# Own products two iterations later, tangent rows by way of DRAM, and VectorE's small chains interleaved

### What is the reference?

```python
# layer 0 (gated graph layer, D = 128)
x_norm = layernorm(x, g_in, b_in)
gate = hard one-hot of softmax(x_norm @ Wn + bn + gumbel(u))   # about half of the nodes
view2 = (adj * gate[:, None] * gate[None, :]) @ x_norm
g = sigmoid(concat(x_norm, view2) @ Wg + bg)
x1 = layernorm(x + layernorm(g * (x_norm @ W1 + b1) + (1 - g) * (view2 @ W2 + b2) + x, g_out, b_out))
# layer 1 (hyperbolic graph layer)
xt = logmap0(proj(mobius_add(proj(mobius_matvec(weight, x1)), hyp_bias)))   # tangent rows
h = relu-layer of expmap0 / logmap0 on (adj @ xt)
out = layernorm(x1 + h)
```

### What does the change do?

Own products come two iterations later (chunk c-9 in iteration c up to 14); chunks 6, 7 and 8 are all in iteration 15, and 9, 10 and 11 in 16, 17 and 18. For chunks 0 to 8 the tangent rows are stored to a DRAM scratch when written, and each own unit loads its half of them back into the free end of its slot in `A`, as the stationary operand. The ring of `XT` is now freed by the store. The last chunk's own product goes column half by column half instead of row block by row block, and the first half is taken when it is done. On VectorE the small chains (`curvature`, `square_norm`, `series`, `factor`) become generators kept in a list `aside`, and one step of each is issued between the steps of the large ones (`affine`, `fuse`) and after each `split_low`, instead of waiting for every step in place. Their algebra is shortened, and some places in the tables move.

```diff
-TAIL_OWN = 14
-OWN_AFTER = {7: 3, 12: 4}
+OWN_PLAN = {9: ((0, 2),), 10: ((1, 2),), 11: ((2, 2),), 12: ((3, 4),), 13: ((4, 2),), 14: ((5, 2),), 15: ((6, 0), (7, 0), (8, 0)),
+    16: ((9, 0),), 17: ((10, 0),), 18: ((11, 0),)}
+TAIL_WAIT = {15: 6, 16: 6, 17: 0, 18: 0}
+KEPT = 9
+STORE_BEFORE = 16
...
-DVE_TAIL = {"affine": 2.02, "m2m": 2.52, "stats2": 2.98, "q": 6.06, "curv0": 7.68, "nm2": 8.76, "fuse": 9,
-    "stats1": 15.48, "curv1": 17.12, "nm1": 17.4, "curv2": 17.54, "tc": 22.43, "k": 26.31, "beta": 31.25}
+DVE_TAIL = {"m2m": 2.2, "affine": 2.52, "q": 6.06, "curv": 7.68, "nm2": 8.76, "fuse": 9, "n8": 9.01,
+    "nm1": 17.4, "tc": 22.43, "k": 26.31, "beta": 31.25}
...
+                    q = k // 2
+                    if q < KEPT:
+                        sp.wait_ge(S["xt_stored"], 16 * (q + 1))
+                        sp.dma_start(A[:, n % RING, 2 * OWN:2 * OWN + 2 * P],
+                                     xt_dram[q * P:(q + 1) * P, k % 2 * 2 * P:(k % 2 + 1) * 2 * P]).then_inc(S[f"ld{n % RING}"], 16)
+
+            def store_xt(q):
+                sp.wait_ge(S["h"], q + 1)
+                wait_n(sp, "xt_stored", 16 * q)
+                sp.dma_start(xt_dram[q * P:(q + 1) * P, :], XT[:, q % 3, :]).then_inc(S["xt_stored"], 16)
...
             for c in range(2, LAST_C + 1):
                 front, late, back = rows_at(c)
+                done = rows_at(c - 1)[2] if c > 2 else None
+                if done is not None and done < KEPT and c < 15:
+                    store_xt(done)
                 for n, unit in enumerate(UNITS):
                     if unit[1] == c and unit[0] == "own":
+                        if c == 15 and unit[2] == STORE_BEFORE:
+                            store_xt(KEPT - 1)
                         load_a(n)
...
+            def pause(ins):
+                mark = link.mark(ins)
+                yield
+                dve.wait_ge(S["dve_link"], mark)
+            aside = []
+            def advance():
+                for part in list(aside):
+                    if next(part, aside) is aside:
+                        aside.remove(part)
+            def finish():
+                while aside:
+                    advance()
+            def main(part):
+                for _ in part:
+                    advance()
...
                 v.tensor_tensor(low(m), loaded(m), high(m).bitcast(F32),
                                 ALU.subtract).then_inc(S["lo"], 1)
+                advance()
...
+            def curvature(back):
...
+                v.scalar_tensor_tensor(out=r["rsc"], in0=r["th"], scalar=MAX_NORM, in1=r["minv"], op0=ALU.min, op1=ALU.mult)
+                yield from pause(v.tensor_scalar(r["tq"], r["th"], MAX_NORM, None, ALU.min))
+                v.tensor_tensor(r["x2"], r["tq"], r["tq"], ALU.mult)
+                yield from pause(v.scalar_tensor_tensor(out=r["w"], in0=r["rsc"], scalar=2.0, in1=PXY[:, back % 2, :], op0=ALU.mult, op1=ALU.mult))
+                v.scalar_tensor_tensor(out=r["den"], in0=r["x2"], scalar=y2[:, 0:1], in1=r["w"], op0=ALU.mult, op1=ALU.add)
+                v.tensor_tensor(r["sum"], r["x2"], r["w"], ALU.add)
+                v.tensor_scalar(r["b"], r["x2"], -1.0, 1.0, ALU.mult, ALU.add)
+                yield from pause(v.scalar_tensor_tensor(out=r["ra"], in0=r["w"], scalar=y21[:, 0:1], in1=r["rsc"], op0=ALU.add, op1=ALU.mult))
+                yield from pause(v.tensor_scalar(r["den"], r["den"], 1.0, MIN_NORM, ALU.add, ALU.max))
+                yield from pause(v.reciprocal(r["den"], r["den"]))
+                v.scalar_tensor_tensor(out=pair["n"][:, BLK:], in0=r["sum"], scalar=y2[:, 0:1], in1=r["den"], op0=ALU.add, op1=ALU.mult)
+                v.tensor_tensor(r["ra"], r["ra"], r["den"], ALU.mult)
+                yield from pause(v.tensor_tensor(r["b"], r["b"], r["den"], ALU.mult))
...
+            def factor(c, p8, back):
+                dve.wait_ge(S["lns"], CURVED[c])
+                yield from pause(v.tensor_tensor(p8["la"], p8["la"], p8["lb"], ALU.subtract))
+                yield from pause(v.tensor_tensor(p8["la"], p8["la"], p8["far"], ALU.mult))
+                yield from pause(v.tensor_tensor(p8["k"], p8["la"], p8["near"], ALU.add))
+                if back is not None:
+                    v.tensor_tensor(r["alpha"], r["ra"], pair["k"][:, BLK:], ALU.mult)
+                    v.tensor_tensor(r["beta"], r["b"], pair["k"][:, BLK:], ALU.mult).then_inc(S["alphabeta"], 1)
...
+                if event == "n8" and some:
+                    finish()
+                    v.tensor_scalar(p8["n"], p8["n"], MIN_NORM2, None, ALU.max).then_inc(S["n8"], 1)
...
                 if event == "beta" and back is not None:
+                    finish()
                     if back >= 3:
-                        dve.wait_ge(S["used"], OWN_DONE[back - 3])
+                        dve.wait_ge(S["xt_stored"], 16 * (back - 2))
...
                 if event == "take":
-                    dve.wait_ge(S["used"], 2 * NT)
+                    dve.wait_ge(S["used"], 2 * NT - 2 + 2 * o)
...
                 if kind == "own":
                     q, t = k // 2, k % 2 * 2 + h
-                    pe.wait_ge(S["h"], q + 1)
+                    if q >= KEPT:
+                        pe.wait_ge(S["h"], q + 1)
...
+                    if q == NCH - 1:
+                        if t == 1:
+                            wait_loaded(pe, n + 1)
+                        i, first = t // 2, t % 2 * 2
+                        for tile in (first, first + 1):
+                            at = (2 * n - k % 2 * 2 + tile)
+                            last = p.matmul(PS[:, 2 + i, 0:OW], XT[:, q % 3, blk(tile)], loaded(at)[:, i * OW:(i + 1) * OW],
+                                            start=False, stop=tile == BLK - 1)
+                        last.then_inc(S["used"], 1)
+                        return
+                    rows = A[:, n % RING, 2 * OWN + h * P:2 * OWN + (h + 1) * P] if q < KEPT else XT[:, q % 3, blk(t)]
```

More of the change, by code:

```diff
@@ L76 @@
 SERIES_BELOW2 = 0.0025
-DVE_FIRST = {"m2m": -2.17, "affine": -0.77, "q": 1.24, "stats2": 2.38, "curv0": 3.59, "curv1": 6.59,
-    "nm2": 10.49, "fuse": 11, "stats1": 11.01, "curv2": 11.36, "nm1": 12.62, "tc": 20.89, "k": 24.2, "beta": 26.3}
+DVE_FIRST = {"m2m": -2.17, "affine": 0.25, "q": 1.24, "curv": 3.59, "nm2": 10.49, "fuse": 11, "n8": 11.01,
+    "nm1": 12.62, "tc": 20.89, "k": 24.2, "beta": 26.3}
 ACT_FIRST = {"mx": -2.51, "tq": 3.85, "tanh": 11.79, "x1": 12.28, "x1t": 16.33, "y1": 19.15, "ln": 24.2, "scale": 26.2}
@@ L102, in chunk_at @@
     return c - SHIFT if SHIFT <= c <= nch + SHIFT - 1 else None
-def own_at(c, nch):
-    return chunk_at(c - 3, nch)
 def work(nch):
@@ L124, in work @@
         mine, coming = coming[:share.get(c, 0)], coming[share.get(c, 0):]
[L125 to L130, removed]
+        for q, after in reversed(OWN_PLAN.get(c, ())):
+            mine[after:after] = [("own", c, 2 * q + i) for i in (0, 1)]
+        wait = TAIL_WAIT.get(c, 0)
         steps += [None] * wait
@@ L159, in build @@
     LAST = {g: max(IN_GROUP[g]) for g in range(len(GROUPS))}
-    OWN_DONE = {t[2] // 2: 2 * n + 2 for n, t in enumerate(UNITS) if t[0] == "own" and t[2] % 2}
     GATED = {f: i + 1 for i, f in enumerate(GATE_ORDER)}
@@ L174, in build, with parts @@
     LOADS = {}
+    def parts(kind, g, k):
+        return BLK // len(GROUPS[g]) if kind == "selected" else 2 if kind == "own" and k // 2 < KEPT else 1
     for n, t in enumerate(UNITS):
         same = [UNITS[i] for i in range(n % RING, n + 1, RING) if (UNITS[i][0] == "selected") == (t[0] == "selected")]
-        LOADS[n] = sum(BLK // len(GROUPS[g]) if kind == "selected" else 1 for kind, g, k in same)
+        LOADS[n] = sum(parts(*unit) for unit in same)
     with ExitStack() as ctx:
@@ L229, in build @@
         NHALF = sb("NHALF", [P, 2 * BLK])
+        LIMITS = sb("LIMITS", [P, 2 * BLK])
         B3 = sb("B3", [P, 3 * P])[:, :]
@@ L268, in build @@
             "v1", "rs1", "nm1", "v2", "rs2", "nm2", "sq",
-            "m2m", "minv", "t", "q", "th", "tq", "rsc", "x2", "w", "uu", "a", "b", "den", "num", "ax", "bw",
-            "bb", "rk", "ra", "alpha", "beta")}
+            "m2m", "minv", "mk", "q", "th", "tq", "rsc", "x2", "w", "sum", "b", "den", "ra", "alpha", "beta")}
         M2 = sb("M2", [P, 2, BLK])
         PXY = sb("PXY", [P, 2, BLK])
-        pair = {n: sb("p_" + n, [P, 2 * BLK]) for n in ("n", "inv", "t", "tc", "ser", "la", "lb", "k")}
+        pair = {n: sb("p_" + n, [P, 2 * BLK]) for n in ("n", "inv", "t", "tc", "ser", "near", "far", "la", "lb", "k")}
         SR = sb("SR", [P, 2, 2 * OB])
@@ L277, in build @@
         y2 = sb("y2", [P, 1])
+        y21 = sb("y21", [P, 1])
         hbs = sb("hbs", [P, 5])
@@ L285, in build @@
         xg_dram = nc.dram_tensor("xg_scratch", [1 + N, P], F32).ap()
+        xt_dram = nc.dram_tensor("xt_scratch", [NCH * P, CW], F32).ap()
         x1_dram = nc.dram_tensor("x1_scratch", [NCH * P, CW], F32).ap()
```

(140 more changed lines are left out.)

5 lines of the change are left out of this document (3 added, 2 removed).

### What did one profiled run look like?

The page is one execution under the profiler, slowest core; times in us unless marked ns, Lnnn a source line. Parts: engine busy times, 40 slices in busy tenths (PEclk is TensorE's granted clock), DMA queues, the critical chain, the costliest instruction groups (busy, mean ns, idle before and its releaser), DMA issues.

```text
span 534.3 us, 6340 instructions; the slowest of 8 cores (525.1 to 534.3 us)
## 1 busy us (share of the span) xinstructions
PE 445.8 (83%) x1695; PEld 288.5 (54%) x1695; DVE 365.0 (68%) x1399; ACT 287.7 (54%) x613; POOL 271.1 (51%) x256
## 2 busy tenths in 40 slices
PE   7778999988889598979999988989998789772960
PEld 3555644456558456646666665557665457451630
DVE  3699980046569547697878787589676678587545
ACT  5778630045467242757386738365655556457632
POOL 4313006678537716844763847467845886123202
PEclk9555999999999979987999999989999999988795
DMA  7699899999999996898895879977985865473000
GB/s 201 197 306 340 243 303 273 289 310 330 340 334 274 302 310 209 219 266 233 238 302 206 250 241 275 294 235 240 309 285 126 290 169 201 118 276 118 2 1 29
DMA packets 40060, 126.68 MB, mean 237 GB/s; under 512 B 5201, under 2 KB 13442, under 8 KB 35154
## 3 DMA queue, kind: packets, MB, share of 16 engines
q0 software_dynamic: 17344, 73.74, 43.0%
q1 hardware_dynamic: 20450, 48.62, 31.9%
q10 hardware_dynamic: 2224, 3.83, 1.9%
HBM read 118.94 MB, written 7.23 MB: 236 GB/s over the span
## 4 chain that ended last, share of the span: by engine, by line
PE 31%; DVE 28%; DMA 13%; POOL 11%; issue 7%; ACT 7%; ACTq 1%; SPq 0%; DVEq 0%; POOLq 0%
DMA A<-in_wide_dram,NODE 7%; PE PS L1349 6%; PE PS L1356 5%; POOL A L617 5%; DMA A<-in_panels_dram,NODE 5%; PE PS L1319 5%; DVE AL L1007 4%; DVE BS L918 3%; PE PS L1277 2%; POOL XGF L622 2%; PE PS L1279 2%; PE PS L1281 2%; ACT AH L791 2%; PE PS L1406 2%; PE PS L1407 2%
## 5 line engine op out<-in xcount | busy, mean ns | idle before, releaser
L1007 DVE TENSOR_TENSOR AL<-A,AH 128x1024 fp32r<-128x1024 f32 x94 | 112.3, 1222 | 44.6 <-ACT AH L791 41.9
L791 ACT ACTIVATE AH<-A 128x1024 fp32r<-128x1024 f32 x94 | 95.1, 1047 | 47.9 <-DMA A<-in_wide_dram,NODE 37.0
L617 POOL DMA_INDIRECT A<-in_panels_dram,NODE x72 | 83.9, 1166 | 45.2 <-PE PS L1349 21.5
L1277 PE MATMUL PS<-AH,XGH 128*128 128x512 f32 x188 | 71.5, 456 | 29.4 <-DVE AL L1007 26.1
L1349 PE MATMUL PS<-A,XGF 128*128 128x512 f32 x152 | 70.3, 597 | 0.6 <-issue 0.6
L1319 PE MATMUL PS<-A,XT 128*128 128x384 f32 x192 | 65.9, 493 | 1.5 <-DVE XT L1165 1.5
L1277 PEld LDWEIGHTS PS<-AH,XGH 128*128 128x128 f32 x188 | 35.1, 198 | 53.8 <-DVE AL L1007 40.9
L1281 PE MATMUL PS<-AH,XGL 128*128 128x512 f32 x188 | 62.4, 408 | 0.0
L1279 PE MATMUL PS<-AL,XGH 128*128 128x512 f32 x188 | 62.4, 408 | 0.0
L677 POOL TENSOR_TENSOR r_rs<-r_v,NHALF 128x4 f32<-128x4 f32 x24 | 28.9, 1204 | 57.5 <-DVE r_v L924 57.5
L1319 PEld LDWEIGHTS PS<-A,XT 128*128 128x128 f32 x192 | 36.4, 194 | 25.3 <-issue 4.4
(11 more groups left out here) (241 smaller groups left out, 807.7 us busy)
## 6 DMA issues: line engine op xcount, KB each, us to landing
A<-in_near_dram SPq DMA_DIRECT2D x24, 768.0 KB
A<-in_dense_dram SPq DMA_DIRECT2D x12, 1024.0 KB
xg_scratch<-PICK SPq DMA_DIRECT2D x12, 256.0 KB
GB<-gate_scratch SPq DMA_DIRECT2D x12, 256.0 KB
XNT<-xnt_scratch SPq DMA_DIRECT2D x12, 256.0 KB
XR<-in_x_dram SPq DMA_DIRECT2D x12, 256.0 KB
XALL<-in_x_dram SPq DMA_DIRECT2D x2, 1024.0 KB, 10.4
A<-in_panels_dram,NODE POOLq DMA_INDIRECT x72
```

The costliest lines, as they stand in the source:

```text
L617: return pool.indirect_dma_start(out=out, out_offset=None, in_=source, in_offset=rows, element_offset=offset)
L791: a.activation(high(m), loaded(m), ACT.Copy).then_inc(S["hi"], 1)
L1007: v.tensor_tensor(low(m), loaded(m), high(m).bitcast(F32), ALU.subtract).then_inc(S["lo"], 1)
L1277: p.matmul(acc, hi, high(m)[:, cols], start=start, stop=False)
```

### How fast was the old version?

| what | value |
|---|---|
| median of 3 runs | 539.64 us (538.19 to 540.29) |
| the profiled execution's own time; span of its slowest core | 536.16 us; 534.3 us |
| PE, DVE, ACT, POOL busy | 83%, 68%, 54%, 51% of the span |
| granted TensorE clock, the eight cores | 0.906 to 0.917 of full speed |
| chain that ended last | PE 31%, DVE 28%, DMA 13%, POOL 11%, issue 7%, ACT 7% |
| own products, PE (line 1319) | 65.9 us in 192 records, one matmul showing as two |

### Did it help?

The kernel now needs 2.6% more time.

The changed kernel takes 553.05 us (median of four runs, 551.69 to 553.91) against 539.45 us for the kernel before beside it. The ratio estimated from the runs is 1.0264, 95% interval 1.0235 to 1.0293 (the two medians alone divide to 1.0252). The range of the prediction ended at 539. Some runs of any of these kernels, the one before included, show the cores of one die or of both at a lower clock and last some per cent longer; the ratios and intervals leave them out, the medians in us do not.

The account below looks back on a forecast made before the run. TensorE was taken as nearest its limit until about 455 us, then a serial tail through VectorE. Gains 5 - 1 + 1.5 + 1.2 + 2, less some interleaving cost, about 9 us: 539.6 to 530.5 us, 8 in 10 within 522 to 539.

Parts of the forecast that it names:

- Transfers there balance roughly: Stretch until about 455 us: two chunks of `near` leave, tangent rows are stored and read back; no time charged.
- strongest way to slower: Own-load queue waits for tangent rows and their store: PE stands 3 us in six iterations, about 548 us; slower had 0.13.
- Own products out of the body: Until about 455 us: two chunks' products leave, 10.8 us of PE work, about half credited: 5 us.
- The tail, expected 3.7 us shorter in sum: Serial chain through VectorE after the body: 1 us charged for returning products, 1.5, 1.2 and 2 us credited.
- The 1.5 us for the last affine: Tail: last chunk's affine no longer waits behind a 1.66 us GpSimd power, with `n8` ahead; 1.5 us off.
- The 1 us for three chunks in PE's hole: Tail: two returning chunks' 10.8 us nearly fit PE's 9.5 us wait for X1; 1 us charged.
- The 1.2 us for the shorter curvature and factor: Tail: last curvature from twenty operations to fourteen, three links fewer there and in the factor; 1.2 us off.
- Half of the last product taken early: End: final 5.41 us product finishes one column half first, VectorE takes it 2.7 us earlier; 2 us credited.

### Why the prediction failed

The prediction was 530.5 us (522 to 539), 9 us under the kernel before, with 0.13 for slower; the kernel took 553.05 us against 539.45.

**Main cause.** The failing step is the prediction's "Transfers there balance roughly", which put the transfers at nothing. It counted bytes where order decides. In the changed kernel the sync engine's queue meets, at the top of each iteration, the store of the previous chunk's tangent rows, and waits there until VectorE has written them. The own loads of the iteration, whose rows were stored two iterations earlier, stand behind it, go out 13.6 us later than in the kernel before (in the iteration looked at, set against the same chunk's sums), and land after PE wants them: PE stands 8.8 to 21.4 us for them by core, 21.4 on the slowest. Between the sums of chunks 5 and 11 the mean core lost 11.6 us: 7.6 us more idle time of PE, and 4.0 us more busy time for the same products at a granted clock of 0.94 instead of 0.98. With the store moved behind the loads and nothing else changed, the kernel took 1.0002 times the kernel before (0.9976 to 1.0029) instead of 1.0264: the whole loss.

**The path that was named and underrated.** The prediction's strongest way to slower was this one: the queue waits for rows, PE stands some 3 us in each of six iterations, 18 us, 548 us. The size of the wait was near (21.4 us in seven waits on the slowest core); the granted clock that fell with it, 0.98 to 0.94, was not in it. It got a small chance with nothing put beside it; the sync queue's timeline of the kernel before would have shown the loads going out well ahead of the rows that the new store waits for.

**What the wait costs depends on what stands behind it.** The same wait put into the kernel before, without any store or read-back, cost 0.5% (1.0051), not 2.6%. With the store and read-back cut to 8 of 512 columns the changed kernel took 1.0131 times; with that and the loads first, 0.9953. So the added bytes cost 0.5% when issued early and 1.3% when issued late. What stands behind the wait is a row of transfers that land one after another: in the iteration looked at, the store, near load, read-back, near load and read-back issued from 363.52 to 365.82 us landed at 369.6, 371.7, 375.0, 378.2 and 382.8 us. The Trainium skill, "DMA: Bandwidth & Descriptors", section "Queues, rings and completion order", says that each DMA engine consumes the descriptors of a ring in order. By that rule a row load starts behind the near loads ahead of it, and the trace agrees: the five landed in the order in which they were issued. Why the same lateness cost 0.5% in the kernel before and 1.8% in the changed kernel with few bytes (1.0131 against 0.9953) stays open: the two kernels differ in their VectorE chains as well.

**Own products out of the body, 5 us.** Right in size and in kind: from front chunk 1 to front chunk 5, where the own products of two chunks are gone, the mean core gained 5.6 us (100.9 to 95.3). PE's busy time fell by 10.3 us there and its idle time rose by 4.8, so about half of the work taken out became time. The next stretch gave it back and more (162.9 to 174.5 us). With the loads early it took 165.7 us in one profile and, with the tail's places put back as well, 162.8 in another: about as before.

**The tail, expected 3.7 us shorter in sum (1 us charged, 1.5 + 1.2 + 2 credited).** It became 2.8 us longer on the mean core (60.0 to 62.8). Its terms, the slowest core after against the slowest core before, each from a start or end to the next in the two timelines (4.0 us longer between these two):

| piece of the tail | before, us | after, us | change |
|---|---|---|---|
| last `tanh` to X1 | 17.6 | 20.3 | +2.7 |
| X1 and its transposes | 2.8 | 3.0 | +0.1 |
| to the end of the last product with the hyperbolic weight | 2.8 | 1.8 | -0.9 |
| to the start of the last own product | 12.8 | 14.0 | +1.2 |
| last own product | 5.4 | 7.1 | +1.7 |
| its end to the end of the span | 17.9 | 17.1 | -0.8 |

- The 1.5 us for the last affine, now free of a GpSimd power ahead of it, was wrong in sign. The table also put `m2m` ahead of the affine, and `m2m` waits for ScalarE: the affine started 4.40 us after its input was there, 1.56 before. With only these two places put back, beside the loads first, it started 0.29 us after its input, so 1.3 of the 1.5 us were there to be had; the rest of the way to X1, with the interleaved steps in it, grew by 1.0. X1 then started 17.4 us after the `tanh` instead of 20.3, and the kernel took 0.9962 times the kernel before (0.993 to 0.9993). That is the only version with all the work that was faster.
- The 1 us for three chunks in PE's hole holds by the letter: 17 us of own products end about 0.7 us after X1 on the slowest core, because X1 itself was late. With X1 early they held the transposes 1.0 to 2.7 us by core.
- The 1.2 us for the shorter curvature and factor were there: the curvature went from 2.8 to about 2.1 us, and the way from the last chunk's hyperbolic `tanh` to its last own product from 8.3 to 7.3 us on every core. But that `tanh` started 2.2 us later behind the weight product (4.5 to 6.7 us), so the piece grew by 1.2 us. It stands on ScalarE behind the scaling of chunk 10, which needs `r_beta`; in the new order VectorE computes `r_beta` only behind `m2m`, that is behind ScalarE's squares of the last chunk, and ScalarE then waited 1.80 us for it. With the two places put back it was still 5.9 us.
- Half of the last product taken early was given 2 us at the end and gave 0.8.
- The last own product itself took 6.9 to 7.1 us instead of 5.4 on five of eight cores, at a lower granted clock; this was not in the sum.

For the `tanh` of the last chunk, first the kernel before on core 2, where `r_beta` is there before the squares (`JUNK`) are done, then the changed kernel on core 5:

```profile
499.03 0.15 DVE L1159 TENSOR_TENSOR r_beta<-r_b,r_rk 128x4 f32<-128x4 f32 x1
500.08 1.26 ACT L871 ACTIVATE HY<-HY,r_alpha 128x128 f32<-128x128 f32 x4
...
516.31 0.17 DVE L1180 TENSOR_SCALAR r_m2m<-M 128x4 f32<-128x4 f32 x1 [3.05 <-ACT JUNK L859]
518.08 1.28 ACT L892 ACTIVATE HY<-HY,r_alpha 128x128 f32<-128x128 f32 x4 [1.80 <-DVE r_beta L1146]
```

So a sum of 9 us of gains met a new wait of up to 21 us that it had set to zero. Without it the gains and losses of body and tail cancelled (1.0002); with the tail's order put back as well, 0.4% remained, by an interval that ends just short of 1.

### What carries over to other kernels?

A queue that issues transfers in program order turns any wait in it into a wait of everything behind it (here the store held the sync queue of the slowest core for 102 us in six waits). When a store that waits for a computed result is put into a queue that also prefetches, put it behind the prefetches, and look in that queue's own timeline for what its wait would hold back. Bytes that balance say nothing about when they are issued. And a shorter chain on an engine pays only where its end is waited for: VectorE lost 19.7 us of busy time here while the kernel became slower.

### What did the runs show of the hardware?

The same 16 records of the last own product took 5.40 us on three cores and 6.87 to 7.09 us on the five others of the same execution. On the slowest core of the changed kernel the granted clock in it was 0.76, against 1.00 in the kernel before and 1.00 in the own product just ahead of it (core 5, windows of the changed kernel; from:to, length, busy time of each engine, clock, DMA share, GB/s):

```profile
527.90:535.10 7.20, 7.11 (x18) 4.06 (x19) 0.56 (x1) 0.00 (x0) 0.00 (x0) 0.76 0.01 3
519.90:525.30 5.40, 5.39 (x16) 2.92 (x16) 2.81 (x22) 2.55 (x5) 1.01 (x1) 1.00 0.00 0
```

0.76 is the mean of a stretch spent partly at 1.2 GHz (0.50 from 529 to 531 us) and partly at 2.4 (1.00 from 532). Ahead of it PE had been idle for 2.70 us; but the three cores that kept 5.40 us had the same 2.70 us idle, so this wait alone does not decide it. What sorts the cores lies some 16 us earlier: on those with 5.40 us PE had stood idle, for 0.2 to 0.5 us, just ahead of the last chunk's transposes, and on the others own products of chunks 6 to 8 ran right up to them. The same sorting holds on all 32 cores of four profiles: the changed kernel, the one with the loads first, and both with few bytes (the shortest idle time with 5.40 us is 0.12 us). Where the tail's places are put back, all 16 cores lack that pause, and 15 took 6.9 to 7.1 us but one 5.40. So it is a sign and not a shown cause.

A transfer's delay under load was not set by its own size: on the slowest core of the changed kernel a read-back of 128 KB, issued behind a near load of 768 KB, took 8.3 us to land in the median and 16.9 us in the iteration looked at; with 4 KB in its place it was still 7.0 us in the median, on the slowest core of that run.
